# Attention passes of a four-layer graph network: scores out of the projection, a maximum by TensorE, signs and masks ahead of G

### Which function is being tuned?

```python
def gat(h, adj, W, a):                      
    Wh = h @ W
    s1, s2 = Wh @ a[:F, 0], Wh @ a[F:, 0]
    e = leaky_relu(s1[:, None] + s2[None, :], 0.2)
    att = softmax(where(adj > 0, e, -9e15), axis=1)
    return elu(att @ Wh)
...
x = layernorm(x + gat(x, adj, W, a))        # pass "gat"
x = layernorm(x + mamba(relu(adj @ x @ gcn_w + gcn_b), ...))
x = layernorm(x + relu(D adj' D (x @ W2) + b))
U = softmax of the masked scores of x       # pass "spread": U @ x, and row sums of U * U / 2
...                                         # feat = soft threshold of U @ x, x and the row sums
pu = U @ feat                               # pass "mix": mixed with feat, x and h0, layernorm
```

### What was edited?

In gat, one matmul with the score weights broadcast over the columns gives the first 512 scores on every partition, in place of a load from DRAM; the projection's matmuls have 130 columns, the last two the scores; and the adjacency's third and fourth parts and the second chunk are issued right behind the first two parts. In gat and spread the maximum over partitions is a transpose, a reduction of four rows and a matmul with ones. In all three passes the signs of two groups and the masks of one stand ahead of G, the rows of a group are scaled in the iteration that uses them, and TensorE waits for a semaphore of G beside that of the masks.

```diff
     adj_u8 = adj[:, :].rearrange("p (t n) -> p t n", t=TILES)
...
+    WH_TILES, WH_RING = 3, 6
+    WH_BANKS = -(-TILES // WH_TILES)
...
+    def wh_tiles(q):
+        return range(q * WH_TILES, min((q + 1) * WH_TILES, TILES))
...
-            W0, W0T, a0, wa = (spare[STEPS - 4][:, 0, :], spare[STEPS - 4][:, 1, :],
-                               spare[STEPS - 4][:, 2, 0:2], spare[STEPS - 4][:, 2, 2:4])
+            W0T, a0 = spare[STEPS - 4][:, 1, :], spare[STEPS - 4][:, 2, 0:2]
+            W0_wa = adj_f32[:, 3, (STEPS - 4) * P:(STEPS - 4) * P + P + 2]
+            W0, wa = W0_wa[:, 0:P], W0_wa[:, P:P + 2]
...
+            pool.memset(ones[:, :], 1.0).then_inc(ones_ready, 1)
...
                 pool.wait_ge(in_loaded, INPUT_LOADS * 16)
                 load_first(0)
                 load_first(1)
-            if not mix:
-                pool.wait_ge(mx_own, 1)
-                pool.partition_all_reduce(mx_g[:, :], mx[:, :], P, bass.bass_isa.ReduceOp.max)\
-                    .then_inc(mx_all, 1)
             if gat:
                 for k in range(2, FIRST_PARTS):
                     load_first(k)
...
-            sp.dma_start(s_now[:, :], row_chunk(0)).then_inc(s_first, 16)
+            if not gat:
+                sp.dma_start(s_now[:, :], row_chunk(0)).then_inc(s_first, 16)
             sp.dma_start(s_next[:, :], row_chunk(1)).then_inc(s_loaded, 16)
...
                 pe.wait_ge(in_loaded, INPUT_LOADS * 16)
                 pe.matmul(bank[0][:, 0:2], W0T, a0, start=True, stop=True).then_inc(wa_done, 1)
                 pe.wait_ge(wa_copied, 1)
-                for t in range(TILES):
-                    mm = pe.matmul(bank[1][:, 2 * t:2 * t + 2], xT[:, t, :], wa, start=True, stop=True)
-                mm.then_inc(cols_done, 1)
-                for g in range(GROUPS):
-                    if g >= 4:
-                        pe.wait_ge(wh_copied, g - 3)
-                    for t in range(GROUP):
-                        mm = pe.matmul(bank[2 + g % 4][:, t * FEAT:(t + 1) * FEAT],
-                                       xT[:, GROUP * g + t, :], W0, start=True, stop=True)
+                pe.matmul(bank[7][:, :], wa[:, 0:1].broadcast_to([P, P]),
+                          xT[:, 0:BLOCKS, :],
+                          start=True, stop=True).then_inc(s_done, 1)
+                for q in range(WH_BANKS):
+                    if q >= WH_RING:
+                        pe.wait_ge(wh_copied, q - WH_RING + 1)
+                    for t in wh_tiles(q):
+                        at = (t % WH_TILES) * (P + 2)
+                        mm = pe.matmul(bank[1 + q % WH_RING][:, at:at + P + 2], xT[:, t, :], W0_wa,
+                                       start=True, stop=True)
                     mm.then_inc(wh_done, 1)
-                    if g == 0:
-                        pe.wait_ge(ident_ready, 1)
-                        pe.wait_ge(cols_copied, 1)
-                        pe.transpose(bank[6][0:TILES, 0:P], s1c[:, :], ident).then_inc(row_done, 1)
+                pe.wait_ge(ident_ready, 1)
+                pe.wait_ge(ones_ready, 1)
+            if not mix:
+                pe.wait_ge(ones_ready, 1)
+                pe.wait_ge(mx_own, 1)
+                pe.transpose(bank[0][0:4, 0:P], mx[:, :], ident_kept[:, :]).then_inc(mx_turned, 1)
+                pe.wait_ge(mx_spread, 1)
+                pe.matmul(bank[0][:, P:P + 4], ones[:, :], mx_diag[:, :], start=True, stop=True).then_inc(mx_all, 1)
+            if gat:
+                pe.wait_ge(s_copied, 1)
+                pe.transpose(bank[7][0:TILES, 0:P], s1c, ident).then_inc(row_done, 1)
                 pe.wait_ge(row_copied, 1)
-                pe.wait_ge(wh_copied, GROUPS)
+                pe.wait_ge(wh_copied, WH_BANKS)
...
                     for g in range(GROUPS):
                         pe.wait_ge(masks_ready, s * GROUPS + (g + 1))
                         pe.sem_inc(pe_passed, 1)
+                        pe.wait_ge(g_built, g + 1)
...
-                def keep_wh(g):
...
+                act.wait_ge(s_done, 1)
+                act.activation(s_now[:, :], bank[7][:, :], ACT.Copy).then_inc(s_copied, 1)
+                def keep_wh(q):
+                    act.wait_ge(cols_copied, q + 1)
+                    here = wh_tiles(q)
+                    act.activation(wh[:, here.start:here.stop, :],
+                                   bank[1 + q % WH_RING][:, 0:len(here) * (P + 2)]
+                                   .rearrange("p (t w) -> p t w", t=len(here))[:, :, 0:P],
                                    ACT.Copy).then_inc(wh_copied, 1)
...
+                for q in range(WH_BANKS):
...
+            def sign(g, t):
+                i = GROUP * g + t
+                return act.activation(m2[:, g % RING, t, :].bitcast(I8), s_now[:, :], ACT.Sign,
+                                      bias=s2c[:, i:i + 1])
+            def first_signs(g):
+                if g == 0:
+                    if gat:
+                        act.drain()
+                    else:
+                        act.wait_ge(s_first, 16)
+                if g >= RING:
+                    act.wait_ge(masks_used, g - RING + 1)
+                for t in range(GROUP):
+                    last = sign(g, t)
+                last.then_inc(signs_ready, 1)
+            first_signs(0)
...
+            first_signs(1)
+            if gat:
+                act.wait_ge(row_done, 1)
+                act.activation(row_sb, bank[7][0:TILES, 0:P], ACT.Copy).then_inc(row_copied, 1)
...
-                high_parts(0)
                 for g in range(GROUPS):
+                    high_parts(g)
...
-                    if g == 0:
-                        act.wait_ge(s_first, 16)
-                    if g >= RING:
-                        act.wait_ge(masks_used, g - RING + 1)
-                    for t in range(GROUP):
-                        last = sign(g, t)
-                    last.then_inc(signs_ready, 1)
-                    if gat and g == 0:
-                        for later in range(4, GROUPS):
-                            keep_wh(later)
-                    if g < GROUPS - 1:
-                        high_parts(g + 1)
+                    if g + 2 < GROUPS:
+                        first_signs(g + 2)
...
+            def make_masks(g, col):
+                if isinstance(col, int):
+                    dve.wait_ge(signs_ready, g + 1)
+                    if gat:
+                        dve.wait_ge(adj_first[g * FIRST_PARTS // GROUPS], 16)
+                edges = adj_u32[:, GROUP * g:GROUP * (g + 1), bass.ds(col * QU, QU)]
+                M1, M2 = (m[:, g % RING, :, :].bitcast(U32) for m in (m1, m2))
+                dve.tensor_tensor(M2, M2, edges, ALU.bitwise_and)
+                dve.drain()
+                dve.tensor_tensor(M1, M2, edges, ALU.bitwise_xor).then_inc(masks_ready, 1)
...
-                dve.wait_ge(cols_done, 1)
-                cols = bank[1][:, 0:2 * TILES].rearrange("p (t c) -> p c t", c=2)
-                dve.tensor_copy(s1c[:, :], cols[:, 0, :])
-                dve.tensor_copy(s2c[:, :], cols[:, 1, :])
-                dve.drain().then_inc(cols_copied, 1)
+                for q in range(WH_BANKS):
+                    dve.wait_ge(wh_done, q + 1)
+                    here = wh_tiles(q)
+                    cols = bank[1 + q % WH_RING][:, 0:len(here) * (P + 2)].rearrange("p (t w) -> p w t", t=len(here))
+                    dve.tensor_copy(s12[:, :, here.start:here.stop], cols[:, P:P + 2, :]).then_inc(cols_copied, 1)
+                dve.drain()
             if not mix:
                 dve.tensor_reduce(mx[:, 3:4], s1c[:, :], AX_X, ALU.max)
                 dve.tensor_reduce(mx[:, 0:1], s2c[:, :], AX_X, ALU.max)
                 dve.drain().then_inc(mx_own, 1)
+                dve.wait_ge(mx_turned, 1)
+                dve.tensor_reduce(mx_row[:, :], bank[0][0:4, 0:P], AX_X, ALU.max)
+                dve.drain()
+                dve.tensor_scalar(mx_diag[:, :], ident_kept[0:4, 0:4], mx_row[:, 0:1], None, ALU.mult)\
+                    .then_inc(mx_spread, 1)
                 dve.wait_ge(mx_all, 1)
+                dve.tensor_copy(mx_g[:, :], bank[0][:, P:P + 4])
+                dve.drain()
...
                 dve.drain().then_inc(args_ready, 1)
+                make_masks(0, 0)
...
-                        dve.wait_ge(wh_copied, g + 1)
+                        dve.wait_ge(wh_copied, -(-GROUP * (g + 1) // WH_TILES))
                         V = wh[:, here, :]
...
-                scale_rows(0)
+                if mix:
+                    make_masks(0, 0)
                 for g in range(GROUPS):
                     here = slice(GROUP * g, GROUP * (g + 1))
                     g32 = g32_sets[g % 2]
-                    if g < GROUPS - 1:
-                        scale_rows(g + 1)
+                    scale_rows(g)
+                    if g + 1 < GROUPS:
+                        make_masks(g + 1, 0)
...
```

(67 more changed lines are left out.)

### Where does the old version spend its time?

How to read it: one execution, slowest core, us unless ns; L and a number is a source line. 1 busy time by engine, 2 the same in 40 slices (tenths; PEclk the granted TensorE clock), 3 DMA queues, 4 the chain that set the end, 5 groups by cost and what they waited for, 6 DMA issues and landing times. The chain is left out here.

```text
span 1643.1 us, 25746 instructions
## 1 busy us (share of the span) xinstructions
PE 1370.2 (83%) x8588; PEld 925.4 (56%) x8588; DVE 1115.1 (68%) x2124; ACT 1001.2 (61%) x1796; POOL 492.9 (30%) x313
## 2 busy tenths in 40 slices
PE   5799799577888988889876489974899994899996
PEld 5688688322343433434332145543788883788885
DVE  2766567406888989989899533326767675777776
ACT  1878578235767767677674310006788783887873
POOL 1011000225877778777786311110000000000000
PEclk9899899787999999999899889986999997999998
DMA  8999910301222222222222365532100102112121
GB/s 113 110 119 115 97 33 13 88 6 40 62 68 78 72 64 65 71 78 72 65 70 73 89 165 164 156 93 64 33 19 26 31 13 65 46 32 64 32 58 33
DMA packets 153587, 113.15 MB, mean 69 GB/s; under 512 B 8072, under 2 KB 132016, under 8 KB 153264
## 3 DMA queue, kind: packets, MB, share of 16 engines
q1 hardware_dynamic: 118608, 89.30, 19.3%
q0 software_dynamic: 34864, 23.07, 13.5%
q10 hardware_dynamic: 48, 0.02, 0.0%
HBM read 135.13 MB, written 10.78 MB: 89 GB/s over the span
## 5 line engine op out<-in xcount | busy, mean ns | idle before, releaser
L1590 DVE TENSOR_TENSOR_SCAN mamba_X<-mamba_dA,mamba_state,mamba_X 128x512 f32<-128x512 f32 x256 | 314.3, 1269 | 37.8 <-ACT mamba_dA L1434 34.8
L1110 POOL TENSOR_TENSOR mamba_X<-mamba_X,mamba_C 128x1024 f32<-128x1024 f32 x128 | 300.9, 2354 | 125.1 <-ACT mamba_state L1467 117.8
L1242 PE MATMUL mamba_y<-mamba_X,kept_ident 128*128 128x512 f32 x512 | 250.8, 613 | 30.2 <-POOL mamba_X L1110 20.0
L439 PE MATMUL gat_bank<-gat_G,gat_m 128*128 128x259 f16 x2048 | 236.5, 279 | 26.3 <-issue 10.5
L439 PE MATMUL spread_bank<-spread_G,spread_m 128*128 128x260 f16 x2048 | 232.1, 276 | 30.5 <-DVE spread_m L641 26.7
L439 PE MATMUL mix_bank<-mix_G,mix_m 128*128 128x256 f16 x2048 | 230.2, 276 | 29.8 <-DVE mix_m L641 25.8
L439 PEld LDWEIGHTS gat_bank<-gat_G,gat_m 128*128 128x128 fp8e4 x2048 | 202.5, 99 | 60.3 <-issue 28.2
L439 PEld LDWEIGHTS spread_bank<-spread_G,spread_m 128*128 128x128 fp8e4 x2048 | 199.5, 98 | 63.1 <-issue 32.0
L439 PEld LDWEIGHTS mix_bank<-mix_G,mix_m 128*128 128x128 fp8e4 x2048 | 202.2, 99 | 57.8 <-issue 32.1
L1434 ACT ACTIVATE mamba_dA<-mamba_dt,mamba_A 128x512 f32<-128x512 f32 x256 | 167.8, 678 | 58.4 <-DVE mamba_X L1590 54.8
L1558 DVE TENSOR_TENSOR mamba_X<-mamba_du,mamba_B 128x1024 f32<-128x1024 f32 x128 | 153.1, 1196 | 59.5 <-POOL mamba_du L1099 46.4
(11 more groups left out here) (291 smaller groups left out, 1597.2 us busy)
## 6 DMA issues: line engine op xcount, KB each, us to landing
mamba_C<-scratch_dt SPq DMA_DIRECT2D x128, 256.0 KB, 3.2
gcn_stage<-kept_adj SPq DMA_DIRECT2D x64, 256.0 KB, 2.7
kept_adj<-in_adjT POOLq DMA_DIRECT2D x7, 2048.0 KB, 42.6
spread_xt<-scratch_x SPq DMA_DIRECT2D x12, 256.0 KB, 3.8
mix_xt<-scratch_feat SPq DMA_DIRECT2D x12, 256.0 KB, 4.9
kept_adj<-in_xT SPq DMA_DIRECT2D x2, 1024.0 KB, 8.0
kept_adj<-in_adjT POOLq DMA_DIRECT2D x4, 512.0 KB, 10.2
gat_xt<-in_x SPq DMA_DIRECT2D x8, 256.0 KB, 6.7
```

The source lines that it names most:

```text
L439: mm = pe.matmul(bank[2 * b + k][:, 0:part_width(k, wide)], mask, Gw[k][:, GROUP * g + t, :], start=(g == 0 and t == 0), stop=(g == GROUPS ...
L1110: pool.tensor_tensor(x, x, per_tile(C[m % CRING][:, :]), ALU.mult).then_inc(hC_ready, 1)
L1242: mm = pe.matmul(ps_y[:, d, :], ident[:, :], X[m % XRING][:, d, :], start=(n == 0), stop=(n == STATE - 1))
L1590: dve.tensor_tensor_scan(x[:, d, :], dA[:, i % ARING, :], x[:, d, :], state[:, n, d:d + 1], ALU.mult, ALU.add).then_inc(scanned, 1)
```

### How fast was the old version?

| | |
|---|---|
| Time, median of 3 runs | 1639.37 us (1639.05 to 1641.38) |
| Profiled execution, its own time | 1644.72 us |
| Span of the profiled execution | 1643.1 us |
| Busy, share of the span | PE 83%, PEld 56%, DVE 68%, ACT 61%, POOL 30% |
| Busy time of the passes' matmuls, 2048 each: gat, spread, mix | 236.5, 232.1, 230.2 us |

### What was expected?

The prediction took gat's end to be bound by the adjacency loads, spread's start by its maximum, and mix's step 0 by VectorE. Its terms, 4.6 + 5.5 + 1 = 11 us, gave 1628.5 us, between 1620 and 1635.

### Faster or slower?

Faster: a run takes 0.82% less time than it did.

| | before | after |
|---|---|---|
| Median | 1639.59 us (1639.05 to 1641.38) | 1626.05 us (1625.02 to 1628.76) |
| Ratio, 95% interval | | 0.9918 (0.9901 to 0.9935) |
| Profiled execution, its own time; its span | 1644.72; 1643.1 us | 1625.02; 1623.5 us |

The kernel is 13.5 us faster. The spans differ by more, 19.6 us: the profiled execution of before lay 5.1 us over its median, that of after 1.0 us under. A trace can be cut by stage, where GpSimd writes its first constant in spread and mix and computes gat's last root; the same cut serves the experiments.

What follows compares the result with a forecast made beforehand.

Steps and rivals of the forecast that it cites:

- The first step: In gat, the end follows the adjacency loads, not scores or G; filling the pause in the loads gains 4.6 us.
- The second step: In spread, the new maximum takes 6 us off the start, 4.5 net of signs; 1 more at the turn.
- The third step: In mix, there is no maximum and the first matmul stays near 1392.0; 1 us gained, with the turn.
- The way to a slower kernel: In spread and mix, ScalarE's high parts show in 8 groups, losing 10 us each: about 1649 us; slower at 0.03.

### Why was the prediction right?

The whole was forecast at 11 us faster, 1628.5 us; it came out 13.5 us faster, 1626.05 us, inside the range of 1620 to 1635. The main cause is shown: about half of the gain is the adjacency loads without a pause, that is, no longer held up after the first two parts until GpSimd has the maximum (alone they made the kernel 6.7 us faster, 1632.66 us), and most of the other half is spread's maximum over partitions by TensorE (added to the loads it took spread from 270.9 to 264.4 us and the kernel to 1628.08 us).

1. The first step said that the end of gat, the first pass, is set neither by the scores nor by G, but by one root of GpSimd, which stands in its program behind the arrival of an adjacency chunk; the store waits for the root, and ScalarE, which holds up TensorE, for the store. This held. After the change that root and gat's last one both came 6.7 us sooner. With the pause alone put back gat ended 1.4 us later than before, although TensorE began 8.6 us sooner; with the root alone moved ahead of the chunk's arrival gat ended 9.4 us sooner than after the change, and the kernel took 1613.92 us, 12.1 us less. So the new projection, the scores in it and the copied row of scores, the largest part of the diff, give gat next to nothing. One detail was off: the prediction let the sooner start lengthen the same wait for the store, and with the pause back it was the one a step sooner that grew, from 3.3 to 11.8 us, behind another root that GpSimd computes after a chunk has arrived; the long one kept its 15.4 us.

2. The size of this term was too small: 4.6 us for the pause, read from one slice of the DMA rate (30 GB/s for 104). The slice ahead of it had lost too, 93 GB/s for 103, which is 0.6 us by the same sum: 6.5 x 10 / 104. The loads alone took 5.5 us off gat in the trace. The whole change gave 6.7; what the other 1.2 us are was not isolated.

3. The second step took 6 us out of spread's start for the maximum and gave 1.5 back to the signs that now stand ahead of the exponentials, with 1 us at the turn to step 1: 5.5 us. The first matmul came 5.9 us sooner and the pass was 6.4 us shorter. TensorE's maximum came 2.0 us after VectorE's own maxima, where 2.5 was forecast. In the old order it took 6.5 to 7.0 us off spread (270.9 and 271.4 to 264.4), and the new order on top of it made spread 0.3 to 0.5 us longer, near the 0.5 us that 1.5 given back and 1 gained at the turn leave. So the split held as well. With GpSimd's slow maximum the new order does help, by about 2 us, since signs and masks are then done during the wait. Two remedies for one wait do not add up.

4. The third step gave mix 1 us, at the turn. It was 2.0 us in the mean of eight traces: TensorE was idle 0.9 us less at the turn, as forecast. The rest goes with a higher granted clock right behind the turn (0.94 to 1.00 with the new order, 0.88 to 0.94 with the old), and whether the order brings that is not shown. The 4.0 us that the first pair of traces shows are not the change's alone.

5. The way to a slower kernel, that ScalarE's high halves show in each group once rows are no longer scaled one group ahead, did not come: in mix the first matmul stands 12.5 us after the pass's start in both kernels, and that of the last two groups 38.0 and 38.1 us; in spread the last two groups start 27.4 us after the first matmul before, and 27.5 after. The masks of the next group cover them.

So all three terms were a little too small, and no error made up for another. The stages add to 6.7 + 6.3 + 2.0 = 15.0 us (spread by the mean of two and three traces), within the interval of the measured gain, 10.7 to 16.2 us. The 2.4 us by which the untouched layers between gat and spread were shorter in the first pair of traces belong to none of it: over eight traces, with the same code there, they take 796.3 to 801.7 us.

### What carries over to other kernels?

Before counting what a shorter prologue saves, follow the pass to its end and ask what it waits for last: here one small instruction in the queue of an engine that also waits for loads, so that a start 8.6 us sooner bought nothing by itself, and a pause in the loads that cost them some 5 us was worth 5.5. When a queue both issues loads and computes something that others wait for, look at the order of the two; moving one root ahead of a wait for a load made the pass 9.4 us shorter (12.1 us in the kernel's time), more than all that the change did to that pass. Where two parts of a change attack the same wait, price them together.

### What did the runs show of the hardware?

GpSimd's maximum took 0.39 us, but in spread GpSimd stood idle ahead of it for 7.4 to 8.7 us in the four traces that have it there. In the kernel before, VectorE's own maxima were there 0.3 us into that time (at 1108.5, for a start at 1117.0). The rows of that program line have a change of the engine's configuration at 1108.5, by GpSimd's sequencer, and the maximum; nothing is shown in between:

```profile
L331 POOLq MODIFY_POOL_CONFIG  x2: 3/6/8, 1108.5 to 1108.5; - x2
L331 POOL PARTITION_ALL_REDUCE spread_mx_g<-spread_mx x1: 387/387/387, 1117.0 to 1117.0; - x1
```

The Trainium skill, GPSIMD Engine Reference, Instruction dispatch, says that the first call of a freshly loaded kernel pays about 6 us for loading its code, with nothing to see in the profile. From the change of configuration to the maximum 7.1 to 8.5 us passed in the four traces, 1 to 2.5 us more; that it is code that is loaded here, no run shows. TensorE and VectorE did the same maximum in 2.0 us from VectorE's own maxima.

The same matmuls of the untouched layers between gat and spread ran at different clocks before and after. A stretch after gat with the same 21 matmuls (7.7 us before, 7.2 after) had a granted clock of 0.83 before and 1.00 after, with a wait of TensorE of 2.3 us for ScalarE in both. The 1.00 is the higher of its two levels throughout. The window before (busy us and instructions of PE, PEld, DVE, ACT, POOL; granted clock; DMA share; GB/s):

```profile
337.30:345.00 7.70, 5.37 (x21) 2.37 (x18) 0.00 (x0) 2.52 (x6) 1.72 (x4) 0.83 0.00 0
```

and after:

```profile
330.80:338.00 7.20, 4.55 (x21) 1.94 (x18) 0.00 (x0) 2.84 (x7) 1.68 (x4) 1.00 0.00 1
```

That is half a microsecond. Over all of these layers, the granted clock is 0.94 in each of the eight traces, and TensorE's busy time 643.0 to 644.5 us in seven of them and 647.3 in that of before; the stage takes 796.3 to 799.3 us in the seven and 801.7 in that of before. The differences among the seven do not follow TensorE's busy time (643.4 us in the trace of 796.3 us, 643.6 in that of 799.0), and their cause is open. Traces of single executions differ by several us in stages that no change touched, as much as some of the terms here; the same stage in several traces tells more than the difference of one pair.
